# A compressed-attention branch placed later in TensorE's order, with half-row transposes and a V build shared with GpSimd

## The chip, the cores and the metric

The kernel runs on one core of a Trainium2 chip. Its time is the device time of one execution in microseconds (us). Five engines work in parallel, each through its own queue in program order: TensorE (PE; PEld is its weight load), VectorE (DVE), ScalarE (ACT), GpSimd (POOL) and SyncE (SP), which starts the DMAs. They wait for each other by semaphores that the program sets by hand.

## What is computed

One transformer layer: attention and a feed-forward part with ternary weights, both added to the input. What matters here is the attention, for 32 heads of 64 columns over 1024 rows. Each head has a local branch (windows of 128 rows that look at themselves and the window before) and a compressed branch: 16 compressed keys and values, each made from 64 rows by a convolution, with a softmax over them.

```python
kb = (k + jnp.tile(k_pos, (1, nc, 1))).reshape(b, H, nc, CBS, DH)
vb = (v + jnp.tile(v_pos, (1, nc, 1))).reshape(b, H, nc, CBS, DH)
ck = jnp.einsum('bhnti,hoit->bhno', kb, kc_w) + kc_b[None, :, None, :]
cv = jnp.einsum('bhnti,hoit->bhno', vb, vc_w) + vc_b[None, :, None, :]
...
cattn = jax.nn.softmax(csim, axis=-1)
comp = jnp.einsum('bhij,bhjd->bhid', cattn, cv)
local = local_attention(q, k, v)
cw = jax.nn.sigmoid(x @ w_comb + b_comb).reshape(b, n, H, 3).transpose(0, 2, 1, 3)
out = (cw[..., 0:1] + cw[..., 1:2]) * local + cw[..., 2:3] * comp
```

## The kernel before

A prologue normalises the input, computes the feed-forward part and the gates. Then sixteen pairs of heads follow, all unrolled, with two slots for weights and for K, Q and V. While one pair's attention runs, the next pair's K, V and Q are projected and its convolution is begun (prep); the last pair has no next one. The order of every engine is written out by hand in its function pair.

TensorE, in pair (L550 to L670): the products that pick the compressed keys and values out of the convolution, the projections k0, k1 of the next pair, the compressed scores, sims(1) (scores of window blocks 2 and 3), then v0, v1, q0, q1, then turn_probs(0), which transposes the probabilities of blocks 0 and 1 (a step is two blocks). Now it waits for pc_ready, that is for c_p, the compressed probabilities, gated and split into a high and a low part by VectorE (L1068 to L1074). It transposes them block by block (L633), ScalarE copies the first half into pc_T (L701) and VectorE the second (L894), and comp_out (L585) multiplies them by cv_bd and so opens the sum in the bank p_o; pv (L577) adds probability times V of the local branch to it. v_back (L453) turns the next pair's V into rows. The convolution (L462) is cut into four parts.

Results of projections and turns go through a ring of two PSUM banks. PAIR_ITEMS (L49) lists their order; names that end in 0 use bank 0, those in 1 bank 1, and a bank is written again only when its last content has been copied out (ring_wait_free, L217). Which engine copies is fixed by name: ScalarE in take and second_half, VectorE in its take (c1, t1).

VectorE in pair (L1045 to L1100) writes ck_bd and cv_bd, copies the gates to gate_p, takes row_scale for each block (a reciprocal of the row sums and a product with the gate, into rloc), adds the positions to the second half of K (build, L902, which writes kvb, the convolution's operand), does the compressed softmax, copies c1 out, builds V's second half, and runs scores for blocks 4 to 7 between. GpSimd (L386 to L415) scales the probabilities by rloc (L392), builds the first halves of K and V (L366) and splits the projection weights of a later pair (L310, L314). ScalarE does the exponentials (L774) and copies turned probabilities (turned, L790).

Of the kernel before, what the change touches and what calls it, by code (L numbers as in the profile page):

```python
# [54 lines left out]
def layer(nc, inp, rms_w, proj_d, pos_d, conv_d, bias_d, w_comb, b_comb, w_out, w1_d, b1, w2_d, b2, out):  # L55
    with ExitStack() as ctx:
# [49 lines left out]
        rloc = sb("rloc", [P, T, 2])  # L106
        gate_p = sb("gate_p", [P, 2, T, 2])
        cs_T = sb("cs_T", [P, 2 * P])
# [8 lines left out]
        c_g = sb("c_g", [P, T * 2])  # L117
        keeps_w2_T_clear = sb("keeps_w2_T_clear", [P, 96])
        pc_T = sb("pc_T", [P, S], F32R)
# [70 lines left out]
        r_ready, p_ready, pt_done, pt_evac = sem("r_ready"), sem("p_ready"), sem("pt_done"), sem("pt_evac")  # L190
        pv_done, o_evac = sem("pv_done"), sem("o_evac")

        step_begun, split_begun = sem("step_begun"), sem("split_begun")
# [88 lines left out]
        def _(pool):  # L282
# [142 lines left out]
        def _(pe):  # L425
# [124 lines left out]
            def pair(i, s, prep):  # L550
# [20 lines left out]

                def pv(step):
                    pe.wait_ge(pt_evac, p * T + (2 * step + 2 + FREE_BANK))
                    for b in (2 * step, 2 * step + 1):
                        for c in range(0 if b else 1, 2):
                            for h in range(2):
                                last = pe.matmul(p_o[64 * h:64 * h + 64, (b % 4) * P:(b % 4 + 1) * P].rearrange("p (s n) -> p s n", s=2),  # L577
                                                 v_tok[s][:, b - 1 + c, 64 * h:64 * h + 64], prob_T[:, :, c, b % 2, h],
                                                 start=False, stop=True, skip_group_check=True)
                        last.then_inc(pv_done, 1)  # L580

                def comp_out(half):
                    pe.wait_ge(emptied[half], pr.ordinal(f"c{half}", PAIR_ITEMS if prep else LAST_ITEMS))
                    pe.wait_ge(o_evac, p * 2 + (half + FREE_BANK))
                    pe.matmul(p_o[:], cv_bd[:], pc_T[:, half * 512:half * 512 + 512], start=True, stop=False,  # L585
                              skip_group_check=True)

# [40 lines left out]
                turn_probs(0)  # L628
                pe.wait_ge(pc_ready, p + 1)
                for half in range(2):  # L630
                    def f(ps, half=half):
                        for j in range(4):
                            last = pe.transpose(ps[0:96, j * P:(j + 1) * P],  # L633
                                                c_p[:, 4 * half + j].rearrange("p a n -> p (a n)").bitcast(F32), ident[:])
                        return last
                    item(f"c{half}", f)
                comp_out(0)
                if prep:
# [3 lines left out]
                    v_back()  # L642
                sims(p, s, 2)
                pv(0)
                if prep:
                    pe.wait_ge(bd_ready, p * 4 + 8)
                    pe.wait_ge(bd2_ready, p * 4 + 8)
                    pe.wait_ge(conv_in[nx], (pr.nxt_use + 1) * 64)
                    pe.wait_ge(csim_read, p + 1)
                    conv(nx, 0, 16)  # L650
                turn_probs(1)
                sims(p, s, 3)
# [31 lines left out]
        def _(act):  # L684
# [6 lines left out]
            def take(name, slot, ps):  # L691
# [7 lines left out]
                if name == "t0":  # L699
                    return act.copy(v_tok[slot][:, :, 0:64], ps[:].rearrange("p (b n) -> p b n", b=T))  # L700
                return act.copy(pc_T[0:96, 0:512], ps[0:96, :])  # L701

# [74 lines left out]
            def pair(i, s, prep):  # L777
# [3 lines left out]
                def evac(name):  # L781
                    act.wait_ge(filled[0], pr.ordinal(name, PAIR_ITEMS if prep else LAST_ITEMS))
                    take(name, s if name == "c0" else pr.nxt, ring[0]).then_inc(emptied[0], 1)

# [7 lines left out]
                def second_half(name):  # L792

                    act.wait_ge(filled[1], pr.ordinal(name))
                    if name == "k1":
                        act.wait_ge(bd2_ready, p * 4 + 6)
                        last = act.copy(k_T[pr.nxt][:, 512:1024], ring[1][:])
# [23 lines left out]
                turned(0)  # L821
                evac("c0")
                if prep:
                    evac("t0")
                exps(p, 4)
                exps(p, 5)
# [21 lines left out]
        def _(dve):  # L848
# [35 lines left out]
            def take(name, slot, ps):  # L884
# [5 lines left out]
                if name == "q1":  # L890
                    return dve.tensor_scalar(q_T[slot][:, 512:1024], ps[:], SCALE, None, ALU.mult)
                if name == "t1":
                    return dve.tensor_copy(v_tok[slot][:, :, 64:128], ps[:].rearrange("p (b n) -> p b n", b=T))
                return dve.tensor_copy(pc_T[0:96, 512:1024], ps[0:96, :])  # L894

            def build(q, kv, ps):

                for h in range(2):
                    r = slice(64 * h, 64 * h + 64)
# [90 lines left out]

            CCHAIN, LCHAIN = 9, 8

# [13 lines left out]
            def pair(i, s, prep):  # L1006
# [9 lines left out]
                def build_half(name):  # L1016
# [3 lines left out]
                    else:  # L1020
                        dve.wait_ge(emptied[1], pr.ordinal(name))
                        build(p + 1, 1, v_T[:, 512:1024])

                def evac(name):
                    dve.wait_ge(filled[1], pr.ordinal(name, PAIR_ITEMS if prep else LAST_ITEMS))
                    take(name, s if name == "c1" else pr.nxt, ring[1]).then_inc(emptied[1], 1)

                def row_scale(b):

                    l[0] += 1  # L1030
                    dve.wait_ge(exp_done, (p * T + b) * 2 + (2 + FREE_EXP))
                    dve.reciprocal(rinv[:, b], lsum[:, b]).then_inc(lchain, 1)
                    dve.wait_ge(lchain, p * LCHAIN + l[0])
                    dve.tensor_tensor(out=rloc[:, b], in0=rinv[:, b], in1=gate_p[:, 0, b], op=ALU.mult).then_inc(r_ready, 1)  # L1034

# [15 lines left out]
                dve.tensor_tensor(out=cv_bd[64:96], in0=cv_f[64:96], in1=cv_bd[64:96], op=ALU.subtract).then_inc(ckcv, 1)  # L1051
                link_c(dve.tensor_copy(gate_p[:].rearrange("p a b c -> p (a b c)"), gate[:, bass.ds(p, 1)].rearrange("p q a b c -> p (q a b c)")))
                row_scale(0)
                row_scale(1)
                if prep:
# [13 lines left out]
                link_c(dve.reciprocal(c_r[:], c_l[:]))  # L1069
                link_c(dve.tensor_tensor(out=c_g[:], in0=c_r[:], in1=gate_p[:, 1].rearrange("p b h -> p (b h)"), op=ALU.mult))  # L1070
                link_c(dve.tensor_tensor(out=c_f[:].rearrange("p b (h n) -> p (b h) n", h=2), in0=ce2,
                                         in1=c_g[:].unsqueeze(2).broadcast_to([P, 2 * T, NB]), op=ALU.mult))
                link_c(dve.tensor_copy(c_p[:, :, 0:3:2], c_f[:].unsqueeze(2).broadcast_to([P, T, 2, 2 * NB])))  # L1073
                dve.tensor_tensor(out=c_p[:, :, 1], in0=c_f[:], in1=c_p[:, :, 0], op=ALU.subtract).then_inc(pc_ready, 1)  # L1074
                row_scale(2)
                row_scale(3)
                evac("c1")
                if prep:
                    build_half("v1")
                scores(p, 4)  # L1080
                scores(p, 5)
                if prep:
                    evac("t1")
                row_scale(4)
# [3 lines left out]
                o_out(0)  # L1088
                row_scale(6)
                row_scale(7)  # L1090
                y_add(0)
# [65 lines left out]
```

## Time and profile before

| | us |
|---|---|
| three runs | 591.58, 591.74, 593.68 (median 591.74) |
| the profiled execution | 593.54 |
| its span, first to last instruction | 591.8 |
| TensorE busy (weight loads) | 538.2 (414.7) |
| VectorE busy | 414.9 |
| ScalarE busy | 298.3 |
| GpSimd busy | 277.2 |

The span counts from the first instruction to the last. Busy times are sums over instructions; an engine that waits inside an instruction (for an operand, say) is counted busy. Matmuls overlap in the pipeline, and their ends are modelled, so the pace of a series is read from the starts of its parts, not from the length of one. A timeline row gives start, duration, engine, line, operation, output and inputs, and in brackets the idle time ahead of it and who ended it.

### The profile page before, as it was taken

The page shows a single profiled execution, that of the slowest core. Times are in us where ns is not written, and L with a number is a line of the kernel's source. Part 1 is how long each engine was busy: PE and PEld are TensorE (multiplying, and loading weights), DVE is VectorE, ACT ScalarE, POOL GpSimd, SP SyncE. Part 2 cuts the span into 40 slices and gives each one's busy share as a digit, 9 for nine tenths or more (in the row PEclk, how much of TensorE's full clock was granted, in tenths as well). Part 3 has the DMA queues.
Part 4 walks back from the last instruction along what each step waited for, and adds up shares of the span by engine and source line. Part 5 has one row for each costly group of instructions (what it writes and reads, how often), then busy time and mean ns, then how long its engine had stood idle before and what let it go on. Part 6 is the DMA issues. An engine that isn't in the chain of part 4 may idle for free.

```text
span 591.8 us, 21057 instructions
## 1 busy us (share of the span) xinstructions
PE 538.2 (91%) x8838; PEld 414.7 (70%) x8838; DVE 414.9 (70%) x1310; ACT 298.3 (50%) x860; POOL 277.2 (47%) x296
## 2 busy tenths in 40 slices
PE   5687999899999999999999999999999989999965
PEld 4465886677777777777776767687777767777744
DVE  6666758386867768586868585858686775858663
ACT  1427736455454637363645554645545372636442
POOL 6581007346463627272727373554646362725131
PEclk9599999999999999999999999999999999999979
DMA  8900019370615244352607080807061432500002
GB/s 300 359 4 1 2 34 425 142 296 28 246 80 207 118 153 172 112 214 69 255 26 299 3 323 3 320 6 298 26 248 78 179 146 95 230 12 2 2 2 73
DMA packets 19679, 82.65 MB, mean 140 GB/s; under 512 B 4736, under 2 KB 8960, under 8 KB 11008
## 3 DMA queue, kind: packets, MB, share of 16 engines
q1 hardware_dynamic: 19584, 81.29, 35.2%
q8 instruction: 70, 1.15, 0.8%
q14 instruction: 25, 0.20, 0.1%
HBM read 80.24 MB, written 1.05 MB: 137 GB/s over the span
## 4 chain that ended last, share of the span: by engine, by line
PE 62%; DVE 22%; issue 9%; ACT 5%; DMA 1%; SPq 0%; DVEq 0%; ACTq 0%
PE bank L594 11%; PE bank L577 10%; PE bank L462 8%; PE bank L444 8%; PE bank L547 6%; PE bank L569 5%; DVE s_neg L1000 3%; DVE c_g L1070 3%; PE bank L633 2%; PE bank L585 2%; PE bank L453 2%; DVE turned_o L1043 2%; ACT turned_o L790 2%; PE bank L615 1%; DVE c_p L1073 1%
## 5 line engine op out<-in xcount | busy, mean ns | idle before, releaser
L392 POOL TENSOR_TENSOR prob_pad<-prob_pad,rloc 128x384 f32<-128x384 f32 (+1 forms) x128 | 101.3, 800 | 250.5 <-DVE rloc L1034 247.0
L774 ACT ACTIVATE prob_pad<-s_neg,ncol 128x192 f32<-128x192 f32 (+1 forms) x256 | 111.7, 438 | 68.1 <-DVE ncol L1000 67.9
L790 ACT COPY turned_o<-bank 128x512 f32<-128x512 f32 (+1 forms) x128 | 64.8, 557 | 69.4 <-PE bank L569 69.3
L444 PE MATMUL bank<-xr_h,pw_h 128*128 128x512 f32 x192 | 79.1, 412 | 5.9 <-issue 4.3
L1039 DVE TENSOR_TENSOR acc<-acc,bank 128x512 f32<-128x512 f32 x64 | 44.0, 688 | 52.7 <-PE bank L594 52.7
L1000 DVE CUSTOM_DVE_ANT_0 s_neg<-bank,mask_l 128x192 f32<-128x192 f32 (+1 forms) x256 | 74.1, 344 | 6.3 <-PE bank L547 5.1
L462 PE MATMUL bank<-conv_w,kvb 128*32 128x64 f32 x4096 | 72.8, 221 | 4.5 <-issue 4.2
L444 PE MATMUL bank<-xr_l,pw_h 128*128 128x512 f32 x192 | 75.8, 395 | 0.0
L444 PE MATMUL bank<-xr_h,pw_l 128*128 128x512 f32 x192 | 75.6, 394 | 0.0
L462 PEld LDWEIGHTS bank<-conv_w,kvb 128*32 128x32 f32 x4096 | 61.0, 110 | 15.2 <-issue 13.0
L594 PE MATMUL bank<-out_w,turned_o 128*128 128x256 f32 x256 | 63.8, 392 | 2.1 <-DVE turned_o L1043 0.8
L594 PEld LDWEIGHTS bank<-out_w,turned_o 128*128 128x128 f32 x256 | 46.0, 189 | 15.3 <-DVE turned_o L1043 7.6
L774 ACT ACTIVATION_READ_ACCUMULATOR prob_pad<-s_neg,ncol 128x1 f32 x256 | 48.0, 188 | 0.0
L366 POOL TENSOR_TENSOR kvb<-v_T,pos_T 64x512 f32<-64x512 f32 x32 | 44.1, 1378 | 7.2 <-ACT v_T L696 5.8
L444 PEld LDWEIGHTS bank<-xr_h,pw_h 128*128 128x128 f32 x192 | 36.7, 191 | 13.8 <-issue 4.7
L569 PEld LDWEIGHTS bank<-ident,prob_pad 64*128 64x128 f32 x960 | 34.7, 138 | 15.4 <-issue 13.8
L1043 DVE COPY turned_o<-bank 128x512 f32<-128x512 f32 x32 | 22.1, 692 | 31.1 <-PE bank L577 31.1
L569 PE MATMUL bank<-ident,prob_pad 64*128 64x64 f32 x960 | 43.6, 229 | 0.1
L444 PEld LDWEIGHTS bank<-xr_l,pw_h 128*128 128x128 f32 x192 | 36.5, 190 | 8.2
L444 PEld LDWEIGHTS bank<-xr_h,pw_l 128*128 128x128 f32 x192 | 36.8, 192 | 6.7
L310 POOL CAST pw_h<-proj_w 128x384 fp32r<-128x384 f32 x32 | 36.9, 1180 | 3.0 <-DMA proj_w<-in_proj_dram 2.8
L577 PE MATMUL bank<-turned_o,kqv 128*64 128x128 f32 x480 | 33.9, 283 | 3.6 <-ACT turned_o L790 2.6
(159 smaller groups left out, 949.8 us busy)
## 6 DMA issues: line engine op xcount, KB each, us to landing
conv_w<-in_conv_dram SPq DMA_DIRECT2D x64, 1024.0 KB, 9.2
proj_w<-in_proj_dram SPq DMA_DIRECT2D x16, 384.0 KB, 3.6
raw<-in_w_dram SPq DMA_DIRECT2D x2, 1024.0 KB, 10.6
out_w<-in_L_attn_w_out_dram SPq DMA_DIRECT2D x16, 128.0 KB, 2.0
acc<-in_L_attn_inp_dram SPq DMA_DIRECT2D x4, 256.0 KB, 3.1
pos_T<-in_pos_dram SPq DMA_DIRECT2D x1, 1024.0 KB, 7.4
out_dram<-acc SPq DMA_DIRECT2D x4, 256.0 KB, 2.2
conv_b<-in_bias_dram SPq DMA_DIRECT2D x16, 16.0 KB, 12.0
```

Source lines behind the costliest of these rows:

```text
L310: pool.tensor_copy(out=pw_h[:, kt], in_=proj_w[slot][:, kt]).then_inc(w_split, 1)
L366: pool.tensor_tensor(out=kvb[r, :, c:c + NB // 2], in0=src, in1=pos, op=ALU.add).then_inc(bd_ready, 1)
L392: pool.tensor_tensor(out=prob[:, b % 4, :, lo:KW], in0=prob[:, b % 4, :, lo:KW], in1=rloc[:, b].unsqueeze(2).broadcast_to([P, 2, KW - lo]) ...
L444: last = pe.matmul(ps[:], w[:, kt, j, :], x[:, kt, half * 512:half * 512 + 512], start=(n == 0), stop=(n == len(parts) - 1))
L462: last = pe.matmul(p_conv[g:g + 32, 0:64], kvb[:, t, 32 * kv:32 * kv + 32], conv_w[slot][:, t, 64 * kv:64 * kv + 64], start=(t < 2), stop= ...
L569: last = pe.transpose(p_pt[sub][:, n:n + 64], prob_pad[q, f:f + P], ident[q, q])
L577: last = pe.matmul(p_o[64 * h:64 * h + 64, (b % 4) * P:(b % 4 + 1) * P].rearrange("p (s n) -> p s n", s=2), v_tok[s][:, b - 1 + c, 64 * h: ...
L594: last = pe.matmul(ps[:, m * DIM:(m + 1) * DIM], o_T[:, half, c:c + P], out_w[s][:], start=True, stop=True)
L774: act.activation(prob[:, b % 4, h, lo:KW], s_neg[:, b % 2, h, lo:KW], ACT.Exp, bias=ncol[:, b, h:h + 1], scale=-1.0, accum_out=lsum[:, b, ...
L790: act.copy(turned_o[:, 0, sub, lo:], p_pt[sub][:, lo:]).then_inc(pt_evac, 1)
L1000: ins = dve.tensor_tensor_reduce(out=s_neg[:, b % 2, h, lo:KW], in0=p_sim[h][:, (b % 2) * 256 + lo:(b % 2) * 256 + KW], in1=mask_l[:, 1 if ...
L1039: dve.tensor_tensor(out=a, in0=a, in1=ring[j % 2][:], op=ALU.add).then_inc(emptied[j % 2], 1)
```

## The change

TensorE now does v_back and sims(2) right behind turn_probs(0). The transposes of c_p become comp_turn, behind sims(2) and ahead of pv(0): sixteen of half the rows (64) each, alternating between the row halves and the two ring banks, instead of eight whole ones. pv(0) now opens the sum in p_o with block 0, and comp_out(0) comes behind the first quarter of the next convolution and adds to it. For the second half of the rows comp_out(1) still opens the sum. The ring order becomes t0, t1, c0, c1. ScalarE copies both c0 and c1 into pc_T; VectorE copies t1 right behind its V build.

row_scale takes two blocks in one reciprocal and one product for steps 0, 1 and 3 (a chain of 5 instead of 8), and reads the gate in place: the copy gate_p goes. VectorE builds only one head of V's second half; GpSimd builds the other, behind its first halves, with a semaphore of its own (bdv_ready) that the convolution waits for.

```diff
-PAIR_ITEMS = ["k0", "k1", "v0", "v1", "q0", "q1", "c0", "c1", "t0", "t1", "y0", "y1", "y2", "y3"]
+PAIR_ITEMS = ["k0", "k1", "v0", "v1", "q0", "q1", "t0", "t1", "c0", "c1", "y0", "y1", "y2", "y3"]
...
                     build(pr.p + 1, pr.nxt, 1)
+                    pool.wait_ge(emptied[1], pr.ordinal("v1"))
+                    pos = pos_T[0:64, pr.p + 1, 1].unsqueeze(2).broadcast_to([64, CBS, NB // 2])
+                    pool.tensor_tensor(out=kvb[0:64, :, 32 + NB // 2:32 + NB], in0=v_T[0:64, 512:1024].rearrange("p (n t) -> p t n", t=CBS),
+                                       in1=pos, op=ALU.add).then_inc(bdv_ready, 1)
                 scale(2)
...
                 def pv(step):
+                    if step == 0:
+                        pe.wait_ge(o_evac, p * 2 + FREE_BANK)
...
-                                                 start=False, stop=True, skip_group_check=True)
+                                                 start=(b == 0), stop=True, skip_group_check=True)
...
+                def comp_turn():
+                    pe.wait_ge(pc_ready, p + 1)
+                    for b in range(2):
+                        ring_wait_free(pe, b, pr.ordinal(f"c{b}", PAIR_ITEMS if prep else LAST_ITEMS))
+                    for j in range(T):
+                        for sub in range(2):
+                            q = slice(64 * sub, 64 * sub + 64)
+                            last = pe.transpose(ring[sub][0:96, 64 * j:64 * j + 64],
+                                                c_p[q, j].rearrange("p a n -> p (a n)").bitcast(F32), ident[q, q])
+                            if j == T - 1:
+                                last.then_inc(filled[sub], 1)
...
-                evac("c0")
-                if prep:
-                    evac("t0")
+                evac("c1")
                 exps(p, 4)
...
-                row_scale(2)
-                row_scale(3)
-                evac("c1")
+                row_scale(2, 2)
                 if prep:
                     build_half("v1")
+                    evac("t1")
                 scores(p, 4)
                 scores(p, 5)
-                if prep:
-                    evac("t1")
```

On TensorE, behind the q projections of a pair with a successor (L569 and L573 are turn_probs, L453 and L457 v_back, L547 and L551 sims, L577 and L583 pv, L462 and L466 the convolution), before:

```order
L569 MATMUL bank<-ident,prob_pad 128x64 [waits p_ready,pt_evac]
L633 MATMUL bank<-ident,c_p 96x128 [waits ring_emptied0,pc_ready]
L633 MATMUL bank<-ident,c_p 96x128 [waits ring_emptied1]
L585 MATMUL bank<-pc_T,cv_bd 128x512 [waits o_evac,ring_emptied0]
L453 MATMUL bank<-ident,v_T 128x64 [waits ring_emptied1,ring_emptied0]
L547 MATMUL bank<-k_T,q_T 64x192 [waits sim_read]
L577 MATMUL bank<-turned_o,v_tok 64x128 [waits pt_evac]
L462 MATMUL bank<-conv_w,kvb 32x64 [waits conv_in1,csim_read,bd2_ready,bd_ready]
L569 MATMUL bank<-ident,prob_pad 128x64 [waits p_ready]
```

and after:

```order
L573 MATMUL bank<-ident,prob_pad 128x64 [waits p_ready,pt_evac]
L457 MATMUL bank<-ident,v_T 128x64 [waits ring_emptied1,ring_emptied0]
L551 MATMUL bank<-kqv 64x192 [waits sim_read]
L595 MATMUL bank<-ident,c_p 96x64 [waits ring_emptied1,ring_emptied0,pc_ready]
L583 MATMUL bank<-turned_o,kqv 64x128 [waits pt_evac,o_evac]
L466 MATMUL bank<-conv_w,kvb 32x64 [waits conv_in0,bdv_ready,csim_read,bd2_ready,bd_ready]
L606 MATMUL bank<-pc_T,cv_bd 128x512 [waits ring_emptied1,ring_emptied0]
L573 MATMUL bank<-ident,prob_pad 128x64 [waits p_ready]
```

The transposes of c_p moved behind v_back and sims, and wait for both ring banks and pc_ready in one place; the product with cv_bd moved behind the convolution.

On VectorE, from the end of the compressed softmax to the scores of block 4 (L1000 and L1017), before:

```order
L1074 TENSOR_TENSOR c_p<-c_f,c_p 128x8x32 [waits cchain]
L1032 RECIPROCAL rinv<-lsum 128x2 [waits exp_done]
L1034 TENSOR_TENSOR rloc<-rinv,gate_p 128x2 [waits lchain]
L894 CAST pc_T<-bank 96x512 [waits ring_filled1]
L902 TENSOR_TENSOR kvb<-v_T,pos_T 64x64x8 [waits ring_emptied1]
L902 TENSOR_TENSOR kvb<-v_T,pos_T 64x64x8
L1000 ISA s_neg,ncol<-bank,mask_l 128x192 [waits sim_done,exp_done]
```

and after:

```order
L1090 TENSOR_TENSOR c_p<-c_f,c_p 128x8x32 [waits cchain]
L1049 RECIPROCAL rinv<-lsum 128x4 [waits exp_done]
L1051 TENSOR_TENSOR rloc<-rinv,gate 128x4 [waits lchain]
L919 TENSOR_TENSOR kvb<-v_T,pos_T 64x64x8 [waits ring_emptied1]
L911 COPY v_tok<-bank 128x8x64 [waits ring_filled1]
L1017 ISA s_neg,ncol<-bank,mask_l 128x192 [waits sim_done,exp_done]
```

The copy of c1 and one build are gone, and the copy of t1 (v_tok) stands ahead of the scores. Reciprocal and product stood twice before.

On GpSimd, between the first two scalings and the next, after:

```order
L366 TENSOR_TENSOR kvb<-k_T,pos_T 64x64x8 [waits bd_ready]
L366 TENSOR_TENSOR kvb<-v_T,pos_T 64x64x8 [waits ring_emptied0,bd_ready]
L366 TENSOR_TENSOR kvb<-v_T,pos_T 64x64x8 [waits bd_ready]
L405 TENSOR_TENSOR kvb<-v_T,pos_T 64x64x8 [waits ring_emptied1,bd_ready]
L392 TENSOR_TENSOR prob_pad<-prob_pad,rloc 128x2x192 [waits r_ready] x2
```

The row of L405 is new; the others stood there before.

## Rows read from the trace of the kernel before

**Rows 1.** Stretches: us from:to, length, busy time by engine, granted clock, DMA.
```profile
86.50:560.50 474.00, 453.16 (x8017) 346.74 (x8014) 340.09 (x1148) 248.42 (x765) 236.54 (x236) 1.00 0.39 151
568.90:572.00 3.10, 3.02 (x17) 2.21 (x21) 1.83 (x6) 0.58 (x1) 1.65 (x2) 0.50 0.02 5
```

**Rows 2.** Timeline of TensorE in a middle pair: start, us, engine, line, operation.
```profile
287.49 0.58 PE L569 MATMUL bank<-ident,prob_pad 64*128 64x64 f32 x12
288.53 1.08 PE L633 MATMUL bank<-ident,c_p 128*96 128x128 f32 x8 [0.46 <-DVE c_p L1074]
289.85 0.50 PE L585 MATMUL bank<-pc_T,cv_bd 128*128 128x512 f32 x1 [0.23 <-ACT pc_T L701]
290.48 0.71 PE L453 MATMUL bank<-ident,v_T 64*128 64x64 f32 x16
291.12 0.88 PE L547 MATMUL bank<-k_T,q_T 64*64 64x192 f32 x16
291.93 0.88 PE L577 MATMUL bank<-turned_o,v_tok 128*64 128x128 f32 x12
292.74 1.10 PE L462 MATMUL bank<-conv_w,kvb 128*32 128x64 f32 x64
293.77 0.71 PE L569 MATMUL bank<-ident,prob_pad 64*128 64x64 f32 x16
```

**Rows 3.** Timeline of VectorE in the same pair.
```profile
278.89 0.18 DVE L1052 COPY gate_p<-gate 128x32 f32<-128x32 f32 x1
...
285.88 1.22 DVE L1070 TENSOR_TENSOR c_g<-c_r,gate_p 128x16 f32<-128x16 f32 x1
...
288.05 0.43 DVE L1074 TENSOR_TENSOR c_p<-c_f,c_p 128x256 fp32r<-128x256 f32 x1
...
288.59 0.16 DVE L1034 TENSOR_TENSOR rloc<-rinv,gate_p 128x2 f32<-128x2 f32 x1
...
290.26 2.25 DVE L902 TENSOR_TENSOR kvb<-v_T,pos_T 64x512 f32<-64x512 f32 x2
...
293.65 0.69 DVE L893 COPY kqv<-bank 128x512 f32<-128x512 f32 x1
```

**Rows 4.** Timeline of GpSimd in the same pair.
```profile
285.69 1.37 POOL L366 TENSOR_TENSOR kvb<-v_T,pos_T 64x512 f32<-64x512 f32 x1
...
288.89 0.83 POOL L392 TENSOR_TENSOR prob_pad<-prob_pad,rloc 128x384 f32<-128x384 f32 x1 [1.83 <-DVE rloc L1034]
...
290.45 1.22 POOL L310 CAST pw_h<-proj_w 128x384 fp32r<-128x384 f32 x1
```

**Rows 5.** Timeline of VectorE in the first pair.
```profile
96.79 1.48 DVE L1073 CAST c_p<-c_f 128x512 fp32r<-128x512 f32 x1
98.31 0.43 DVE L1074 TENSOR_TENSOR c_p<-c_f,c_p 128x256 fp32r<-128x256 f32 x1
```

**Rows 6.** Timeline of GpSimd in the first pair.
```profile
96.34 1.65 POOL L366 TENSOR_TENSOR kvb<-v_T,pos_T 64x512 f32<-64x512 f32 x1
```

**Rows 7.** Instructions of single lines: count, duration in ns as min/median/max, first and last start.
```profile
L902 DVE TENSOR_TENSOR kvb<-v_T,pos_T x30: 1052/1093/1137, 100.5 to 543.8; 64x512 f32<-64x512 f32 x30
L1070 DVE TENSOR_TENSOR c_g<-c_r,gate_p x16: 176/1218/1235, 95.3 to 567.4; 128x16 f32<-128x16 f32 x16
```

**Rows 8.** Timeline of ScalarE in the middle pair.
```profile
287.61 0.58 ACT L801 ACTIVATE kqv<-bank 128x512 f32<-128x512 f32 x1
...
289.21 0.58 ACT L701 CAST pc_T<-bank 96x512 fp32r<-96x512 f32 x1 [0.23 <-PE bank L633]
```

**Rows 9.** The chain that ended last, in the pair before: start, length to the next piece.
```profile
267.93 0.42 PE bank L585
```

**Rows 10.** Timeline of TensorE in the first and in the last pair.
```profile
107.74 1.02 PE L462 MATMUL bank<-conv_w,kvb 128*32 128x64 f32 x57 [1.94 <-issue]
...
568.98 1.94 PE L633 MATMUL bank<-ident,c_p 128*96 128x128 f32 x8 [3.89 <-DVE c_p L1074]
```

**Rows 11.** Timeline of ScalarE in the last pair.
```profile
573.95 0.46 ACT L774 ACTIVATE prob_pad<-s_neg,ncol 128x192 f32<-128x192 f32 x1 [3.27 <-DVE ncol L1000]
```

More of the change, by code:

```diff
@@ L106, in layer @@
         rloc = sb("rloc", [P, T, 2])
-        gate_p = sb("gate_p", [P, 2, T, 2])
         cs_T = sb("cs_T", [P, 2 * P])
@@ L117, in layer @@
         c_g = sb("c_g", [P, T * 2])
-        keeps_w2_T_clear = sb("keeps_w2_T_clear", [P, 96])
+        keeps_w2_T_clear = sb("keeps_w2_T_clear", [P, 128])
         pc_T = sb("pc_T", [P, S], F32R)
@@ L191, in layer @@
         pv_done, o_evac = sem("pv_done"), sem("o_evac")
+        bdv_ready = sem("bdv_ready")
         step_begun, split_begun = sem("step_begun"), sem("split_begun")
@@ L578, in pv @@
                                                  v_tok[s][:, b - 1 + c, 64 * h:64 * h + 64], prob_T[:, :, c, b % 2, h],
-                                                 start=False, stop=True, skip_group_check=True)
+                                                 start=(b == 0), stop=True, skip_group_check=True)
                         last.then_inc(pv_done, 1)
-                def comp_out(half):
[L583 to L586, printed above, removed]
+                def comp_turn():
[9 more added lines that the diff above has]
+                                last.then_inc(filled[sub], 1)
+                def comp_out(half):
+                    if half == 0:
+                        for b in range(2):
+                            pe.wait_ge(emptied[b], pr.ordinal(f"c{b}", PAIR_ITEMS if prep else LAST_ITEMS))
+                    else:
+                        pe.wait_ge(o_evac, p * 2 + (1 + FREE_BANK))
+                    pe.matmul(p_o[:].rearrange("p (b s n) -> p b s n", b=4, s=2), cv_bd[:],
+                              pc_T[:].rearrange("p (s b n) -> p b s n", s=2, b=T)[:, 4 * half:4 * half + 4],
+                              start=(half == 1), stop=False, skip_group_check=True)
                 def y(j):
@@ L628, in pair @@
                 turn_probs(0)
[L629 to L637, printed above, removed]
                 if prep:
@@ L643, in pair @@
                 sims(p, s, 2)
+                comp_turn()
                 pv(0)
@@ L646, in pair @@
                     pe.wait_ge(bd_ready, p * 4 + 8)
-                    pe.wait_ge(bd2_ready, p * 4 + 8)
+                    pe.wait_ge(bd2_ready, p * 3 + 7)
+                    pe.wait_ge(bdv_ready, p + 1)
                     pe.wait_ge(conv_in[nx], (pr.nxt_use + 1) * 64)
@@ L650, in pair @@
                     conv(nx, 0, 16)
+                comp_out(0)
                 turn_probs(1)
@@ L700, in take @@
                     return act.copy(v_tok[slot][:, :, 0:64], ps[:].rearrange("p (b n) -> p b n", b=T))
-                return act.copy(pc_T[0:96, 0:512], ps[0:96, :])
+                half = slice(512 * int(name[1]), 512 * int(name[1]) + 512)
+                return act.copy(pc_T[0:96, half], ps[0:96, :])
             def load_table(func):
@@ L781, in evac @@
                 def evac(name):
-                    act.wait_ge(filled[0], pr.ordinal(name, PAIR_ITEMS if prep else LAST_ITEMS))
-                    take(name, s if name == "c0" else pr.nxt, ring[0]).then_inc(emptied[0], 1)
+                    b = int(name[1])
+                    act.wait_ge(filled[b], pr.ordinal(name, PAIR_ITEMS if prep else LAST_ITEMS))
+                    take(name, pr.nxt, ring[b]).then_inc(emptied[b], 1)
                 def turned(step):
@@ L795, in second_half @@
                     if name == "k1":
-                        act.wait_ge(bd2_ready, p * 4 + 6)
+                        act.wait_ge(bd2_ready, p * 3 + 6)
                         last = act.copy(k_T[pr.nxt][:, 512:1024], ring[1][:])
@@ L821, in pair @@
                 turned(0)
-                evac("c0")
                 if prep:
                     evac("t0")
+                evac("c0")
+                evac("c1")
                 exps(p, 4)
@@ L891, in take, with build @@
                     return dve.tensor_scalar(q_T[slot][:, 512:1024], ps[:], SCALE, None, ALU.mult)
[L892 to L898, printed above, removed]
+                return dve.tensor_copy(v_tok[slot][:, :, 64:128], ps[:].rearrange("p (b n) -> p b n", b=T))
+            def build(q, kv, ps, heads=(0, 1)):
+                for h in heads:
                     r = slice(64 * h, 64 * h + 64)
@@ L989, in _ @@
             dve.wait_ge(gates, 2)
-            CCHAIN, LCHAIN = 9, 8
+            CCHAIN, LCHAIN = 8, 5
             def scores(p, b):
@@ L1021, in build_half, with row_scale @@
                         dve.wait_ge(emptied[1], pr.ordinal(name))
-                        build(p + 1, 1, v_T[:, 512:1024])
+                        build(p + 1, 1, v_T[:, 512:1024], heads=(1,))
                 def evac(name):
                     dve.wait_ge(filled[1], pr.ordinal(name, PAIR_ITEMS if prep else LAST_ITEMS))
-                    take(name, s if name == "c1" else pr.nxt, ring[1]).then_inc(emptied[1], 1)
-                def row_scale(b):
+                    take(name, pr.nxt, ring[1]).then_inc(emptied[1], 1)
+                def row_scale(b, n=1):
                     l[0] += 1
-                    dve.wait_ge(exp_done, (p * T + b) * 2 + (2 + FREE_EXP))
-                    dve.reciprocal(rinv[:, b], lsum[:, b]).then_inc(lchain, 1)
+                    dve.wait_ge(exp_done, (p * T + b + n - 1) * 2 + (2 + FREE_EXP))
+                    dve.reciprocal(rinv[:, b:b + n], lsum[:, b:b + n]).then_inc(lchain, 1)
                     dve.wait_ge(lchain, p * LCHAIN + l[0])
-                    dve.tensor_tensor(out=rloc[:, b], in0=rinv[:, b], in1=gate_p[:, 0, b], op=ALU.mult).then_inc(r_ready, 1)
+                    dve.tensor_tensor(out=rloc[:, b:b + n], in0=rinv[:, b:b + n], in1=gate[:, p, 0, b:b + n],
+                                      op=ALU.mult).then_inc(r_ready, n)
                 def y_add(j):
@@ L1051, in pair @@
                 dve.tensor_tensor(out=cv_bd[64:96], in0=cv_f[64:96], in1=cv_bd[64:96], op=ALU.subtract).then_inc(ckcv, 1)
-                link_c(dve.tensor_copy(gate_p[:].rearrange("p a b c -> p (a b c)"), gate[:, bass.ds(p, 1)].rearrange("p q a b c -> p (q a b c)")))
-                row_scale(0)
-                row_scale(1)
+                row_scale(0, 2)
                 if prep:
@@ L1069, in pair @@
                 link_c(dve.reciprocal(c_r[:], c_l[:]))
-                link_c(dve.tensor_tensor(out=c_g[:], in0=c_r[:], in1=gate_p[:, 1].rearrange("p b h -> p (b h)"), op=ALU.mult))
+                link_c(dve.tensor_tensor(out=c_g[:], in0=c_r[:], in1=gate[:, p, 1].rearrange("p b h -> p (b h)"), op=ALU.mult))
                 link_c(dve.tensor_tensor(out=c_f[:].rearrange("p b (h n) -> p (b h) n", h=2), in0=ce2,
@@ L1088, in pair @@
                 o_out(0)
-                row_scale(6)
-                row_scale(7)
+                row_scale(6, 2)
                 y_add(0)
```

## The prediction

> **What bounds the kernel now.** I read the stretches first. In the 474 us from the first pair of heads to the last one TensorE is busy for 453 us at a granted clock of 1.00, far above every other engine [rows 1]: the kernel is one TensorE queue, and a change is worth what it takes from that queue or from the waits in it. Next I read TensorE's timeline of one pair in the middle; the fifteen pairs with a successor take 474 / 15 = 31.6 us each. The reader should see two waits in it: 0.46 us before the transposes of the compressed probabilities (L633), put down to VectorE's c_p, and 0.23 us before the product with cv_bd (L585) [rows 2]. Then I read VectorE, GpSimd and ScalarE at the same minutes [rows 3, 4, 8], since those decide what TensorE will wait for when its order changes. All times below are those of this pair; the piece that changes runs from 288.0 to 293.77, where turn_probs(1) starts.
>
> **Part 1, TensorE's new order.** Steps by their starts [rows 2]: v_back 0.64 us, sims 0.81, prob times V of step 0 0.81, a quarter of the convolution 1.03. The cv_bd product is 0.42 by the chain [rows 9], 0.50 by its own row, whose end is modelled; I take 0.42. The eight whole transposes are replaced by sixteen over half the rows. Their nearest row is v_back: sixteen of 64 columns on alternating row halves in 0.64, so 0.64 against the eight's 0.88 (288.53 to about 289.41, from 1.08 less its tail); by weight columns alone, 96 for 128, it could be 0.48. The new order lets v_back and sims(2) run where TensorE waited: v_back must now see the ring bank that ScalarE empties of q1 at 287.61 + 0.58 = 288.19 [rows 8], so it starts at 288.23, and TensorE stands before comp_turn at 288.23 + 0.64 + 0.81 = 289.68. If nothing held it there, turn_probs(1) would start at 289.68 + 0.64 + 0.81 + 1.03 + 0.42 = 292.58, 1.19 us earlier than now.
>
> **Part 2, what holds it there.** comp_turn waits for three things: pc_ready, and both ring banks. Since the ring order is now t0, t1, c0, c1, bank 1 is free only when **VectorE has copied t1 out**. VectorE stands in order: c_p, row_scale(2, 2), half the V build, then t1. So TensorE waits for all of that, although v_back filled the bank long before. From the end of c_p: row scale 0.27 (288.48 to 288.59 + 0.16 = 288.75), one build instead of two, then the copy 0.69 [rows 3]. A build from v_T takes 1.09 (median of 30; 1.05 at least) [rows 7], and 2.25 for two [rows 3]. Sum, with about 0.06 off for the overlap of instructions that don't depend on each other: 1.99, and 0.05 until TensorE starts (288.48 to 288.53) [rows 2, 3]: c_p's end plus 2.04.
>
> **Part 3, when c_p ends.** Before, it ends at 288.05 + 0.43 = 288.48 [rows 3]. Removed ahead of it: the gate_p copy, 0.18 plus a link, and one reciprocal and product; VectorE and, through r_ready, GpSimd's scale and K build come 0.2 to 0.3 us earlier, but the V build does not, because it waits for v0 on TensorE's clock. Added: a third V build on GpSimd, 1.37 us, from 285.69 + 1.37 + 0.07 = 287.13 on [rows 4]. It has no free cover. c_g takes 1.22 us here and 0.18 where GpSimd is idle [rows 3, 7]; it ends at 287.10, right behind GpSimd's build at 287.06. So this operation and GpSimd's build don't run together. The first pair shows what comes next when a build follows: the cast into c_p took 1.48 instead of 0.43 and ended 0.28 after GpSimd's build, itself stretched to 1.65, and c_p was whole 0.75 after that build's end (97.99 to 98.74) [rows 5, 6]. Transferred: the third build ends at 287.13 + 1.65 = 288.78, c_p at 289.53. If the 0.2 to 0.3 lets c_g slip in between GpSimd's two V builds, the next product is held up in its place, and c_p ends some 0.2 earlier, at 289.33. Bounds 289.2 to 289.7; I take 289.4, that is 0.9 later than before.
>
> The Trainium skill, SBUF — State Buffer, "Who interferes with whom", says that VectorE with two SBUF inputs or in a two-port mode and GpSimd's SBUF reads exclude each other for the whole instruction, and that the one issued first goes first. By that rule the third build costs the chain what the first pair shows, and the trace agrees for c_g and c_p. It doesn't agree everywhere: the V build on VectorE at 290.26 and GpSimd's cast from 290.45 ran side by side, at 1.1 and 1.22 us [rows 3, 4].
>
> **Part 4, the sum for one pair.** comp_turn starts at 289.4 + 2.04 = 291.44 instead of 289.68, a new wait of about 1.8 us; turn_probs(1) starts 0.64 + 0.81 + 1.03 + 0.42 = 2.90 later, at 294.34: **0.57 us later than before**, for 15 pairs 8.6 us. Nothing behind gives it back: from turn_probs(1) on TensorE's queue is the same and full. ScalarE takes c0 and c1 in two copies of 0.58 [rows 8] while TensorE does step 0 and the convolution, 1.84 us, so comp_out(0) doesn't wait; the exponentials of block 4 start behind c1 at about 293.3 as before, 1.7 us ahead of their use. GpSimd's third build has ended before the convolution wants it. The other row-scale merges and the dropped c1 copy lie beside TensorE's work and count nothing.
>
> **Part 5, the last pair** has no t1, no V build and an idle GpSimd. There the first exponential of block 4 waited until 573.95 [rows 11] behind c0, sims and scores. Now sims(2) runs early; comp_turn starts as L633 did at 568.98 [rows 10], at half clock [rows 1] 1.28 us, then ScalarE's two copies, 1.1: exponentials from 571.4, a gain of 2.5, which the chain to the end keeps.
>
> **Sum:** 8.6 - 2.5 = +6.1 us on the profiled execution's 593.54 (its span is 591.8), so 599.6. That execution is the upper of two levels that the runs show, 0.3% over the median of 591.74; against the median I forecast **598**.
>
> **The rivals.** (a) Forecast, comp_turn behind t1 and a delayed c_p: between c_p at 289.2 with 0.48 us of transposes and 289.7 with 0.14 more to start, 0.2 to 0.96 per pair, +0.5 to +11.9: 592 to 604. (b) **The third build doesn't hold up VectorE.** Then c_p ends at 288.2 to 288.48, comp_turn starts at 290.24 to 290.52, and each pair gains 0.35 to 0.63; with the last pair -8 to -12: 580 to 584. The point from which this decides is c_p at 288.83. For it speaks the pair of rows that ran side by side; against it the first pair's 1.48. (c) GpSimd's scale(2) takes the operands first and VectorE's build waits for it, 0.83 [rows 4]: 12 us more, 610. Against: the build is issued some 0.15 us before scale(2) is released; by the skill's rule of the first issued it would then go first. (d) The change does all that it says and the compressed branch vanishes from TensorE's path: 1.19 in each pair and 2.5: -20, 571. It needs t1 out at 289.63, when c_p itself is barely written. (e) The new wait lowers TensorE's clock. After 1.94 us without work the convolution kept its pace, 57 in 1.02 us [rows 10]; after 3.89 us the clock was 0.50 [rows 1, 10]. At half clock the 2.9 us behind the wait double: 44 us more, 642.
>
> **How the numbers follow.** Chances: (a) 0.60, (b) 0.20, (c) 0.09, (d) 0.07, (e) 0.04. The prediction is (a)'s. The range takes (a) whole and (b), with a little above (a) for unsized starts: 580 to 606; (a) alone would be 592 to 604. Some 0.5% is what a measurement of this kernel can tell from no change, 3 us: faster than 588.8 are (b) and (d), 0.26; between 588.8 and 594.7 lies the lower end of (a), 0.12; slower 0.62.
>
> **What would show it.** In the profile after: TensorE's transposes of c_p with the longest idle time of a pair, about 1.8 us, released by VectorE's copy of t1; three V builds in a row on GpSimd, and a cast or product of c_p of over 1 us beside the third; c_p whole some 0.75 us after the third build's end; pairs of 31.7 us; the last pair shorter by about 2.5. If c_p is whole before 288.8 in this pair's time, or comp_turn is released by c_p itself, part 3 or part 2 is wrong, and the time falls below the one before.

## The result and the profile after

The changed kernel takes 611.15 us (median of four runs, 610.52 to 614.1), the kernel before 591.74. The ratio is 1.033, with a 95% interval of 1.029 to 1.037: slower, as forecast, but by 19 us instead of 6, and outside the range of 580 to 606. The profiled execution took 610.52 us, its span is 608.8. VectorE's busy time fell by 35 us and TensorE's rose by 4 only; the time went into a wait of TensorE and into its clock.

Page of the kernel after: the span, and the granted clock of TensorE in forty slices, in tenths.

```profile
span 608.8 us, 21233 instructions
PEclk8599999998999899989999899989998999999989
```

The single slices of 8 between the 9s were not there before:

```profile
PEclk9599999999999999999999999999999999999979
```

To see what they are, here are three pairs of heads in a row, from start to start, and below them the four stretches of another pair (us from:to, length, busy time and count by engine, granted clock, DMA; see [rows 1]).

```profile
122.95:156.24 33.29, 31.09 (x544) 24.09 (x546) 20.48 (x67) 16.75 (x53) 16.75 (x17) 0.95 0.37 144
156.24:187.98 31.74, 29.54 (x544) 22.77 (x546) 20.48 (x67) 16.84 (x54) 16.74 (x17) 1.00 0.39 152
187.98:221.27 33.29, 31.09 (x545) 24.07 (x546) 20.48 (x67) 16.75 (x53) 16.74 (x17) 0.95 0.38 145
286.25:297.25 11.00, 11.00 (x80) 8.19 (x80) 9.13 (x26) 6.11 (x20) 7.66 (x7) 1.00 0.86 334
297.25:301.25 4.00, 2.02 (x51) 1.55 (x48) 3.77 (x9) 1.58 (x4) 2.81 (x3) 1.00 0.65 270
301.25:306.25 5.00, 5.00 (x112) 4.00 (x110) 1.37 (x10) 3.10 (x11) 3.27 (x6) 0.66 0.01 3
306.25:319.54 13.29, 13.06 (x321) 10.22 (x313) 6.21 (x24) 6.04 (x21) 3.00 (x4) 1.00 0.02 4
```

There are two kinds of pairs. Those at a clock of 1.00 take 31.75 us, 0.67 more than the 31.08 us that half of the pairs took before, which is the forecast's mechanism. The others take 33.2 us at a mean clock of 0.95; all of the loss sits in the 5 us behind the wait, where the clock is 0.66. Of the fourteen pairs from the second to the last but one, eight are of the slow kind.

TensorE in a pair at full clock, from v_back on; it answers to [rows 2].

```profile
167.59 0.71 PE L457 MATMUL bank<-ident,v_T 64*128 64x64 f32 x16 [0.26 <-ACT kqv L819]
168.23 0.88 PE L551 MATMUL bank<-k_T,q_T 64*64 64x192 f32 x16
170.82 0.65 PE L595 MATMUL bank<-ident,c_p 64*96 64x64 f32 x16 [1.71 <-DVE kqv L911]
171.41 0.88 PE L583 MATMUL bank<-turned_o,v_tok 128*64 128x128 f32 x12
172.21 1.10 PE L466 MATMUL bank<-conv_w,kvb 128*32 128x64 f32 x64
173.24 0.49 PE L606 MATMUL bank<-pc_T,cv_bd 128*128 128x512 f32 x1
173.67 0.71 PE L573 MATMUL bank<-ident,prob_pad 64*128 64x64 f32 x16
```

The two waits of 0.46 and 0.23 us are gone, and one of 1.71 has come, released by VectorE's copy of t1 (kqv and v_tok are the two slots of V's rows). The same place in the pair that starts at 286.25, where the clock falls:

```profile
300.84 0.65 PE L595 MATMUL bank<-ident,c_p 64*96 64x64 f32 x16 [1.72 <-DVE kqv L911]
301.42 1.38 PE L583 MATMUL bank<-turned_o,v_tok 128*64 128x128 f32 x12
302.73 1.94 PE L466 MATMUL bank<-conv_w,kvb 128*32 128x64 f32 x64
304.60 0.70 PE L606 MATMUL bank<-pc_T,cv_bd 128*128 128x512 f32 x1
305.23 0.71 PE L573 MATMUL bank<-ident,prob_pad 64*128 64x64 f32 x16
```

The wait is equal (1.72), and comp_turn starts as far into the pair, 14.59 us against 14.58. But step 0 and the convolution take 3.18 us from start to start (301.42 to 304.60) instead of 1.83, and the way from comp_turn to turn_probs(1) is 4.39 us instead of 2.85.

VectorE in this pair, from the last sum of the compressed softmax (c_l) to the copy of t1; it answers to [rows 3, 5].

```profile
294.13 0.41 DVE L1084 TENSOR_REDUCE c_l<-c_e 128x16 f32<-128x256 f32 x1
...
294.86 0.17 DVE L1086 TENSOR_TENSOR c_g<-c_r,gate 128x16 f32<-128x16 f32 x1
295.07 1.52 DVE L1087 TENSOR_TENSOR c_f<-c_e,c_g 128x256 f32<-128x256 f32 x1
296.63 1.47 DVE L1089 CAST c_p<-c_f 128x512 fp32r<-128x512 f32 x1
298.13 0.43 DVE L1090 TENSOR_TENSOR c_p<-c_f,c_p 128x256 fp32r<-128x256 f32 x1
...
298.95 1.02 DVE L919 TENSOR_TENSOR kvb<-v_T,pos_T 64x512 f32<-64x512 f32 x1
300.00 0.69 DVE L911 COPY kqv<-bank 128x512 f32<-128x512 f32 x1
```

Before, c_f and the cast into c_p took this long in the middle pair:

```profile
287.13 0.42 DVE L1071 TENSOR_TENSOR c_f<-c_e,c_g 128x256 f32<-128x256 f32 x1
287.59 0.43 DVE L1073 CAST c_p<-c_f 128x512 fp32r<-128x512 f32 x1
```

GpSimd beside VectorE in the kernel after; it answers to [rows 4, 6].

```profile
293.49 2.82 POOL L366 TENSOR_TENSOR kvb<-v_T,pos_T 64x512 f32<-64x512 f32 x2 [0.67 <-ACT v_T L712]
296.39 1.42 POOL L405 TENSOR_TENSOR kvb<-v_T,pos_T 64x512 f32<-64x512 f32 x1
299.00 2.39 POOL L392 TENSOR_TENSOR prob_pad<-prob_pad,rloc 128x384 f32<-128x384 f32 x2 [1.19 <-DVE rloc L1051]
301.34 0.95 POOL L310 CAST pw_h<-proj_w 128x384 fp32r<-128x384 f32 x2
```

c_g came 0.28 us earlier in its pair (8.61 us from the start instead of 8.89) and slipped in between GpSimd's first two V builds (0.17 us). Then c_f stood behind the second, 1.52 instead of 0.42, and the cast behind the third build (L405), 1.47 instead of 0.43. c_p is whole at 298.56, 0.75 us behind the third build's end at 297.81, as in the first pair before.

**Where the 17.0 us between the two spans are.** The first pair starts 0.5 us later and is 1.2 longer; the fourteen pairs behind it take 456.7 us instead of 439.3; the last pair takes 29.2 instead of 31.4. That is 0.5 + 1.2 + 17.4 - 2.2 = 16.9. The 17.4 are 14 times 0.67, that is 9.4; 8 times 1.50 at the low clock, that is 12.0; and about 4 us that went the other way: before, the same pairs held 4.2 us beyond the 31.08 (pairs of up to 32.9 us), 2.1 of them gaps in which TensorE waited for nothing that the profile shows and the rest inside series of matmuls; after, they add 0.3.

### The profile page after: what moved, and what is told of

The parts are those of the page before. It is cut to its first block, busy times and chain, and to the rows that moved or that the text cites. A ratio compares the mean times of both kernels' runs of the same rounds, so it can differ in the third digit from the quotient of the medians.

```text
span 608.8 us, 21233 instructions
## 1 busy us (share of the span) xinstructions
PE 542.0 (89%) x8966; PEld 420.3 (69%) x8966; DVE 379.9 (62%) x1167; ACT 304.9 (50%) x876; POOL 289.5 (48%) x311
## 4 chain that ended last, share of the span: by engine, by line
PE 59%; DVE 27%; issue 10%; ACT 3%; DMA 1%; DVEq 0%; SPq 0%; ACTq 0%
PE bank L583 11%; PE bank L616 10%; PE bank L466 9%; PE bank L448 8%; PE bank L573 5%; PE bank L551 4%; DVE c_p L1089 4%; DVE c_f L1087 3%; DVE s_neg L1017 3%; PE bank L606 2%; PE bank L595 2%; DVE turned_o L1061 2%; ACT turned_o L808 2%; DVE kvb L919 1%; PE bank L637 1%
## 5 line engine op out<-in xcount | busy, mean ns | idle before, releaser
L392 POOL TENSOR_TENSOR prob_pad<-prob_pad,rloc 128x384 f32<-128x384 f32 (+1 forms) x128 | 112.1, 891 | 250.5 <-DVE rloc L1051 249.0
L1017 DVE CUSTOM_DVE_ANT_0 s_neg<-bank,mask_l 128x192 f32<-128x192 f32 (+1 forms) x256 | 73.9, 343 | 28.5 <-PE bank L551 27.9
L466 PE MATMUL bank<-conv_w,kvb 128*32 128x64 f32 x4096 | 76.3, 231 | 0.0
L466 PEld LDWEIGHTS bank<-conv_w,kvb 128*32 128x32 f32 x4096 | 65.5, 117 | 10.2 <-issue 8.0
L573 PEld LDWEIGHTS bank<-ident,prob_pad 64*128 64x128 f32 x960 | 36.0, 142 | 18.2 <-issue 18.2
L573 PE MATMUL bank<-ident,prob_pad 64*128 64x64 f32 x960 | 44.9, 234 | 0.0
L583 PE MATMUL bank<-turned_o,kqv 128*64 128x128 f32 x480 | 36.0, 294 | 3.5 <-ACT turned_o L808 2.6
L718 ACT CAST pc_T<-bank 96x512 fp32r<-96x512 f32 x32 | 17.1, 583 | 42.7 <-PE bank L595 42.7
```

Of the source, the lines that this page charges most:

```text
L466: last = pe.matmul(p_conv[g:g + 32, 0:64], kvb[:, t, 32 * kv:32 * kv + 32], conv_w[slot][:, t, 64 * kv:64 * kv + 64], start=(t < 2), stop= ...
L573: last = pe.transpose(p_pt[sub][:, n:n + 64], prob_pad[q, f:f + P], ident[q, q])
L1017: ins = dve.tensor_tensor_reduce(out=s_neg[:, b % 2, h, lo:KW], in0=p_sim[h][:, (b % 2) * 256 + lo:(b % 2) * 256 + KW], in1=mask_l[:, 1 if ...
```

## The experiments

All ratios are against the kernel before, timed on the same chip (592.6 us in both sets).

**1. TensorE kept at work through the wait.**

```diff
                 sims(p, s, 2)
+                if prep:
+                    for _ in range(14):
+                        pe.matmul(p_conv[:, 64:128], ident[:], ident[:, 0:64], start=True, stop=True, skip_group_check=True)
                 comp_turn()
```

> The changed kernel with fourteen products of 64 columns (the identity with itself, into 64 unused columns of the convolution's PSUM bank) in TensorE's queue ahead of comp_turn, so that TensorE works through most of the 1.7 us that it now waits there. Nothing else moves. Theory (the wait lowers TensorE's clock): the granted clock stays at 1.00 in all fifteen pairs, none is longer than 31.9 us, and 8 pairs lose the 1.5 us that they have over the others, with about 1 us in the first pair: 611 - 13 = 598 us. Rival (the 33.2 us pairs have another cause, such as the operands or a queue in those pairs): about half of the pairs stay at 33.2 us and the time at 611, or above it by what the fillers cost.

Measured: 618.1 us, ratio 1.043 (1.041 to 1.046). I had sized the fillers wrongly. TensorE's timeline shows that fourteen took 3.3 us (they are recorded as 28), twice the wait, so that comp_turn now stands behind them:

```profile
300.45 3.34 PE L659 MATMUL bank<-ident 128*128 128x64 f32 x28
303.72 0.65 PE L595 MATMUL bank<-ident,c_p 64*96 64x64 f32 x16
304.30 0.88 PE L583 MATMUL bank<-turned_o,v_tok 128*64 128x128 f32 x12
305.10 1.10 PE L466 MATMUL bank<-conv_w,kvb 128*32 128x64 f32 x64
```

Every pair from the second to the last but one takes 33.2 to 33.4 us, so the time says nothing for or against the theory; but there is only one kind of pair left, step 0 and the convolution keep their full pace in all of them, and the stretch behind the fillers stands at 1.00:

```profile
303.70:308.70 5.00, 5.00 (x174) 4.04 (x177) 1.07 (x7) 3.90 (x12) 1.78 (x3) 1.00 0.01 3
```

**2. The same with six fillers.** The edit is that of the first with `range(6)`.

> As the first of the filler runs, with six products instead of fourteen: fourteen took 3.3 us in each pair, 1.5 longer than the wait, so that comp_turn started that much later. Six take 1.4 us and end inside the wait of 1.7. Theory (the wait lowers TensorE's clock, and that costs 1.5 us in the pairs where it happens): comp_turn starts 14.6 us into each pair as before, all pairs are 31.7 to 31.9 us, clock 1.00: 597 to 600 us, against 611 without fillers. Rival (pairs of 33.2 us come from something else): 611.

Measured: 599.5 us (six runs, 596.9 to 601.1), ratio 1.012 (1.009 to 1.014). TensorE's timeline of one pair, and the stretch behind the wait:

```profile
295.13 1.55 PE L659 MATMUL bank<-ident 128*128 128x64 f32 x12
296.95 0.65 PE L595 MATMUL bank<-ident,c_p 64*96 64x64 f32 x16 [0.27 <-DVE kqv L914]
297.54 0.88 PE L583 MATMUL bank<-turned_o,v_tok 128*64 128x128 f32 x12
```

```profile
297.00:302.00 5.00, 5.00 (x177) 4.06 (x181) 2.17 (x15) 3.90 (x12) 3.28 (x6) 1.00 0.01 3
```

comp_turn starts 14.65 us into the pair, where it did without fillers, and is released by t1 as there; the fourteen pairs from the second to the last but one all take 31.7 to 32.1 us. So the idle TensorE is what lowers the clock, and that costs the 2.1% between 1.033 and 1.012, some 12 us. What is left, 7 us, is close to the 6.1 of the prediction's sum, but partly by luck. Of the 7.2 us between the two profiled spans, 6.4 lie in the fifteen pairs (8.6 forecast) and -1.2 in the last (-2.5 forecast). The other 2.0 lie ahead of the first pair, which starts at 88.5 us instead of 86.5; that start lies anywhere from 86.3 to 88.5 in the kernels profiled here.

**3. t1 copied first.**

```diff
+                if prep:
+                    evac("t1")
                 row_scale(2, 2)
                 if prep:
                     build_half("v1")
-                    evac("t1")
```

> The changed kernel with VectorE's copy of t1 directly behind c_p, ahead of row_scale(2, 2) and the V build. Theory (comp_turn is held by t1 behind row scale and build): it starts 0.8 us behind c_p's end instead of 2.3, pairs of about 30.3 us, the wait is 0.4 us, the clock stays at 1.00: 575 to 580 us. Rival (c_p itself, held up by GpSimd's third build, is what comp_turn waits for, and t1's place matters little): pairs of over 31 us, over 590.

Measured: 578.1 us, ratio 0.976 (0.971 to 0.980); pairs of 30.2 to 30.5 us, one of 31.0. TensorE's timeline at comp_turn:

```profile
317.35 0.65 PE L595 MATMUL bank<-ident,c_p 64*96 64x64 f32 x16 [0.18 <-DVE v_tok L911]
```

The wait shrinks from 1.71 to 0.18 us by the place of one copy, and with it the low clock goes: the granted clock is 1.00 in all fifteen pairs with a successor. The expectation held. This version beats both kernels, by 2.4% and 5.5%.

**4. No third build on GpSimd** (VectorE builds both heads; the rest of the change stays).

```diff
...
-                    pool.wait_ge(emptied[1], pr.ordinal("v1"))
-                    pos = pos_T[0:64, pr.p + 1, 1].unsqueeze(2).broadcast_to([64, CBS, NB // 2])
-                    pool.tensor_tensor(out=kvb[0:64, :, 32 + NB // 2:32 + NB], in0=v_T[0:64, 512:1024].rearrange("p (n t) -> p t n", t=CBS),
-                                       in1=pos, op=ALU.add).then_inc(bdv_ready, 1)
...
-                        build(p + 1, 1, v_T[:, 512:1024], heads=(1,))
+                        build(p + 1, 1, v_T[:, 512:1024])
```

> The changed kernel with both heads of V's second half built on VectorE again, and no third build on GpSimd. Theory (GpSimd's third build holds c_p up by about the length of the build that it takes from VectorE): c_p ends about 1.1 us earlier, t1 is out only some 0.1 to 0.3 us earlier, comp_turn still waits 1.4 to 1.7 us, pairs of 31.5 us or, with the clock at half, 33: 594 to 611. Rival (the third build costs the chain little and only relieves VectorE): t1 comes 1 us later than in the changed kernel and the time rises over 615.

Measured: 618.7 us, ratio 1.043 (1.040 to 1.047). VectorE's timeline in one pair:

```profile
299.44 0.43 DVE L1083 CAST c_p<-c_f 128x512 fp32r<-128x512 f32 x1
299.90 0.43 DVE L1084 TENSOR_TENSOR c_p<-c_f,c_p 128x256 fp32r<-128x256 f32 x1
...
300.61 2.51 DVE L913 TENSOR_TENSOR kvb<-v_T,pos_T 64x512 f32<-64x512 f32 x2
303.14 0.69 DVE L905 COPY kqv<-bank 128x512 f32<-128x512 f32 x1
```

The first half of the expectation holds: the cast takes 0.43 again, and c_p is whole 11.29 us into the pair instead of 12.31, 1.02 earlier. The second half missed: the two builds take 2.51 us where I had 2.1, because GpSimd's scaling now runs against them, so t1 is out 0.3 us later instead of earlier. Pairs at full clock take 32.06 us, 0.3 more than with the third build; the wait is 2.05 us, and ten of the fourteen pairs are of the slow kind (33.5 to 33.6). The time lies where the rival had it, over 615, but not by the rival's way: t1 came 0.3 us later and not 1, and two more slow pairs did the rest. So the third build costs c_p 1.0 us and yet pays for itself by 0.3 as long as t1 stands behind it.

**5. The third build alone in the kernel before.** The edit adds the GpSimd lines of the fourth experiment's diff to the kernel before, with heads=(1,) on VectorE and the waits for the new semaphore.

> The kernel before with nothing but the third V build on GpSimd (VectorE builds one head of V's second half). Theory: c_p ends 0.8 to 1.1 us later, TensorE's wait at the transposes of c_p grows from 0.46 to about 1.4 us and nothing behind gives it back: pairs of 32 us, 603 to 608. Rival (the build finds a gap in VectorE's chain): within 3 us of the kernel before, or below it.

Measured: 612.7 us, ratio 1.035 (1.032 to 1.038). VectorE, GpSimd and TensorE in one pair:

```profile
294.60 1.46 DVE L1079 CAST c_p<-c_f 128x512 fp32r<-128x512 f32 x1
```

```profile
294.14 1.62 POOL L406 TENSOR_TENSOR kvb<-v_T,pos_T 64x512 f32<-64x512 f32 x1
```

```profile
296.57 1.08 PE L638 MATMUL bank<-ident,c_p 128*96 128x128 f32 x8 [1.50 <-DVE c_p L1080]
```

These are the first pair's numbers of before [rows 5, 6], now in every pair: the cast 1.46, the build 1.62, and TensorE's wait 1.50 instead of 0.46, 1.04 more. Eleven of the fourteen pairs take 32.1 to 32.6 us. The other three take 33.6, with a clock of 0.70 in the 5 us behind the wait (363.00 to 368.00 in one of them); the expectation of 603 to 608 had left that out. This execution took 610.2 us at a mean granted clock of 0.975; the other three took 612.5 to 614.7 us at 0.961 to 0.966, with more of the low clock.

**6. t1 first, and the third build behind c_p.** The edit comes on top of the third experiment's.

```diff
                     pool.wait_ge(emptied[1], pr.ordinal("v1"))
+                    pool.wait_ge(pc_ready, pr.p + 1)
```

> t1 copied directly behind c_p, and in addition GpSimd's third V build waits for c_p to be whole. Theory (the third build holds up the chain into c_p by 1.0 us): c_p ends 1.0 us earlier, comp_turn is then held by nothing but v_back and sims: no wait there, pairs of 30.0 us, 2 to 4 us below the run with t1 alone, 573 to 577. Rival (the build's delay moves into the convolution, which waits for it, or into row scale, which it blocks): the same 578 or slower, with a wait ahead of the convolution or of turn_probs(1).

Measured: 578.3 us (six runs, 574.5 to 579.9), ratio 0.975 (0.972 to 0.978); above the 573 to 577 expected, and not to be told from the third experiment. VectorE's and TensorE's timelines:

```profile
315.32 0.43 DVE L1090 CAST c_p<-c_f 128x512 fp32r<-128x512 f32 x1
...
317.05 0.69 DVE L912 COPY v_tok<-bank 128x512 f32<-128x512 f32 x1 [0.84 <-PE bank L458]
```

```profile
317.89 0.65 PE L596 MATMUL bank<-ident,c_p 64*96 64x64 f32 x16
```

The cast is free, c_p is whole 0.84 us before v_back has filled t1's bank, and comp_turn starts without a wait that the profile notes. Pairs take 30.1 us in the best cases instead of 30.2, but three of the fourteen take 31.0 to 31.6. So of the wait of 0.18 us only 0.1 was gained in a pair, and gaps of up to 0.6 us in the convolution that the profile puts down to nothing (2.0 us in all) took that back.

**7. t1 first, both heads on VectorE.** The edits of the third and the fourth together.

> t1 copied directly behind c_p, both heads of V's second half built on VectorE, none on GpSimd: what the share for GpSimd is worth once t1 is out of the way. Theory: comp_turn starts without a wait, but VectorE's two builds (2.1 to 2.5 us) end about 1 us after TensorE reaches the convolution; pairs of 30.8 to 31.3 us: 585 to 592. Rival (the two builds are hidden): 575 to 578.

Measured: 595.1 us (ten runs, 591.6 to 597.6), ratio 1.004 (1.002 to 1.006). TensorE and VectorE in one pair:

```profile
326.01 0.65 PE L590 MATMUL bank<-ident,c_p 64*96 64x64 f32 x16
326.59 0.88 PE L578 MATMUL bank<-turned_o,kqv 128*64 128x128 f32 x12
328.73 1.10 PE L461 MATMUL bank<-conv_w,kvb 128*32 128x64 f32 x64 [1.27 <-issue]
```

```profile
326.13 2.50 DVE L913 TENSOR_TENSOR kvb<-v_T,pos_T 64x512 f32<-64x512 f32 x2
```

comp_turn doesn't wait; the convolution does, 1.27 us, until VectorE's second build has ended at 328.63 (the profile names no releaser, but the instruction waits for that build's semaphore, and starts 0.1 us behind it). Most pairs take 31.44 us, 0.14 above the expectation, and the time is 3 us above it. The share for GpSimd is worth 1.2 us in each pair once t1 is out of the way. This wait of 1.27 us comes once in each pair too, and the clock doesn't fall for it; the one 8 here lies in the first pair:

```profile
PEclk9599999899999999999999999999999999999979
```

## Why the prediction was wrong

**The path was right, and its terms nearly.** Put into the pair of the prediction: c_p was forecast 12.41 us after the pair's start and came at 12.31, by the second of part 3's two ways (c_g slips in between the V builds and the next product is held up); comp_turn at 14.45 and came at 14.59 (0.15 us, not 0.05, passed between t1's end at 300.69 and TensorE's start). turn_probs(1) was to start 0.57 us later than before; it started 17.43 us into the pair instead of 16.78, 0.65 later. Sixteen half-row transposes took 0.59 from start to start (0.64 forecast). The last pair gained 2.2 us (2.5 forecast). With the clock kept up by six fillers the kernel took 599.5 us, near the forecast of 598, in part by luck (experiment 2). Two sums of the prediction are off without harm. The upper bound of rival (a), 0.96, counts 0.14 us in all from t1's end to TensorE's start, not 0.14 more than before; as worded it would be 1.01, which is still 604. And (b) and (d) add up to 0.27, not 0.26.

**The step that failed is the clock behind the new wait: the sum puts it at nothing, and rival (e), which has it, got 0.04.** I took that from one row, the 1.94 us gap in the first pair behind which the convolution kept its pace [rows 10]. One gap without a drop was no ground for fifteen: here a wait of 1.71 us lowered the clock in eight pairs of fourteen and didn't in six, with the same wait to a few hundredths (one of the six had 1.93). The eight cost 12 us. The price in rival (e) was wrong the other way: I had 2.9 us of doubled work in every pair, and it was 1.5 in about half of them. With 1.5 us in eight pairs the forecast of 598 would have been 610.

**Rival (b)** falls: the cast took 1.46 to 1.47 us in each of these fourteen pairs, and experiments 4 and 5 take the third build out and put it in, for 1.02 and 1.04 us. **Rival (c)** falls as well: the build on VectorE started at 298.95 and took 1.02 us, undisturbed, and it was GpSimd that waited: its two scalings took 2.39 us from 299.00, against 1.61 before. **Rival (d)** needed t1 out of the way; experiment 3 did that and came to 578.

**A row misread.** In part 3 I took VectorE's build at 290.26 and GpSimd's cast from 290.45 as two that ran side by side. In the kernel after, where no build of VectorE runs beside them, two such casts take 0.95 us together, 0.5 each (301.34 above). So the 1.22 us [rows 4] was 0.5 of work and a wait of 0.7 within the instruction, for VectorE's build, which had started first. I had held these two rows against the Trainium skill (SBUF — State Buffer, "Who interferes with whom"), by which the one issued first holds the shared ports for its whole instruction. The rows shown here agree with that rule: c_f, the cast of c_p and GpSimd's scaling each waited for the one that had started first. The misreading had spoken for rival (b).

**What stays open.** What decides in which pairs the clock falls. The eight and the six differ in nothing that I found ahead of the wait. And what the small delays inside TensorE's queue come from, which cost the kernel before 4 us in these pairs. They nearly vanish in the kernel after and in experiments 1 and 4, and are there in 5 (1.6 us) and 6 (4 us). A long wait in the pair doesn't decide it: experiment 1 has none, and experiment 5 has 1.50 us. No run here takes them apart.

## What to carry to other kernels

When a ring or a buffer order is changed, write down for each wait not only who fills the buffer but which engine empties it and what stands ahead of that copy in its queue: here one copy behind 1.4 us of other work turned a gain of 0.9 us per pair (31.08 to 30.22, as in experiment 3) into a loss, and moving it ahead of three instructions turned 1.033 into 0.976. Work that was given to GpSimd was charged here to VectorE's products of two operands in SBUF and to its cast into c_p, but not to its reduction (c_l took 0.41 us in the middle of a build) and not to its reads of scores from PSUM (0.35 us beside the same build). It belongs beside those, not beside a chain that others wait for. And a new wait on a full TensorE should be priced with the clock that it may cost behind it.

## What the runs showed of the hardware that I had not expected

- Waits of TensorE of about 2 us and less, coming once in each pair, lower its granted clock in part of the pairs. Of the fourteen from the second to the last but one it fell in none with 0.2 to 0.5 us (experiments 2 and 3) or with 1.27 (experiment 7), in three with 1.50 (experiment 5), in eight with 1.71 and in ten with 2.05 (experiment 4), each counted in one profiled execution. The clock goes to its lower level (0.5 of full speed, 1.2 GHz) for some 3 us, and a pair loses 1.5 us by it. Fillers of no use to the result kept it at 2.4 GHz and made the kernel 12 us faster, with 1.4 us more of TensorE's work in every pair.
- A wait between VectorE and GpSimd looks like work: the same cast took 0.5 or 1.22 us on GpSimd, and the same product of 16 columns 0.17 or 1.22 on VectorE, with nothing in the idle columns.
